# A graph network on one core: relus moved to VectorE, rounds of 12 groups, one row tile each for SyncE and ScalarE

## The chip, the core and the metric

The kernel runs on one core of a Trainium2 chip. A core has TensorE (PE: matmuls, with a separate weight load, PEld), VectorE (DVE), ScalarE (ACT), GpSimd (POOL) and SyncE (SP, which here only issues transfers). ScalarE and SyncE have hardware queues on which they issue DMA transfers; POOL issues indirect gathers. The metric is device time of one execution in microseconds, the median of several runs.

## What is computed

12,500 nodes with 128 features, 212,500 edges sorted by destination, 16 attributes per edge, three layers. After a layer norm with a relu and an encoder matmul, each layer does:

```python
e = edge_attr @ edge_w[l] + edge_b[l]
msg = jax.nn.relu(h_list[l][src] + e)
agg = jax.ops.segment_sum(msg, dst, num_segments=n_nodes)
z = (1.0 + eps[l]) * h_list[l] + agg
z = jax.nn.relu(z @ mlp_w1[l] + mlp_b1[l]) @ mlp_w2[l] + mlp_b2[l]
h_list.append(jax.nn.relu(z))
```

The output is `x + concat(h_list) @ out_w + out_b`. The costly part is `h_list[l][src]`: 212,500 rows of 512 bytes are fetched by index in every layer.

## The kernel before

Edges are cut into tiles of 128 and groups of 4 tiles (`TG`); there are 1661 tiles and 416 groups per layer (`NG`; the last group has one tile). Groups go through a ring of slots in SBUF (`rows`, `RING` = 16 slots), so a *round* is 16 groups and a layer has 26 rounds. All engines walk the groups in order, each with its own instruction stream, and meet through semaphores:

- POOL (L416 to L431, all groups unrolled) issues one indirect gather per tile (L399: 128 rows of `h_table` by `idx`), after the sums of the group that used the slot before (`agg_done`).
- PE makes the edge terms of group k + 2 (`edge_terms`, L669: attributes times edge weights into a PSUM bank of three, `e_ps`), then the window sums of group k (`window_sums`, L673: rows times a one-hot matrix), after its relu (`relued`).
- DVE makes the one-hot matrix (L914), adds an earlier group's window to the aggregate (L924), then adds the edge terms to the rows (`add_terms`, L928, PSUM plus SBUF into SBUF).
- ACT does the relu of the rows in place (L584).

In two groups of a round the fourth tile isn't gathered by POOL. Its 128 rows come one by one through hardware queues, each a DMA of 512 bytes to an address that is first loaded into a register (`row_at`). SP fetches all of group 14 and the first 48 rows of group 13 (L329 to L336, in chunks of 16 addresses); ACT fetches the other 80 rows of group 13, 8 rows after each of ten relus (L568 to L574). SP waits for `agg_done` of the slot in the round before (L338 to L349). All 26 rounds are fetched so.

```python
freed(SHARED_GROUP)
fetch_rows(b, 1, SHARED_GROUP, SHARED_BY_SYNC, shared_fetched)
freed(SYNC_GROUP)
fetch_rows(b, 0, SYNC_GROUP, EP, sync_fetched)
```

The node part runs inside the edge part. Every 8 groups (a half) may take on one *unit* of 512 nodes whose edges are all summed; a table (`unit_at`) says which. Its steps go with groups 1 to 5 of the half: `node_z` and `node_h` on PE, `relu_z` and `relu_h` on ACT (L522 to L536), `node_out` on PE, `node_take` on DVE (L960), `store` on ACT (L546). ACT also loads the attributes of the half after next (L564). A layer's gathers read the table that the layer before stored, so POOL and SP wait at a layer's start until all of it is stored.

Ahead of layer 0 there is a preamble: norm, encoder, the first part of the output product, index tables.

Of the kernel before, what the change touches and what calls it, by code (L numbers as in the profile page):

```python
# [5 lines left out]
P = 128  # L6
D = 128
KE = 16
WIN = 64
TG = 4  # L10
EP = P
HB = 8
RING = 16
UT = 4
UC = UT * P
# [6 lines left out]
SYNC_GROUP, SHARED_GROUP = 14, 13  # L22
SHARED_BY_SYNC = 48
CHUNK = 16
ACT_ROWS = 8
# [4 lines left out]
def gnn_kernel(nc, x_t, src_t, src_g, dst_t, dst_g, ea_t, enc_w, enc_b, edge_w, edge_b, w1, b1, w2, b2,  # L30
# [17 lines left out]
    NB = NGP // HB  # L48
    NBU = NG // HB
# [7 lines left out]
    assert ND * UT + LAST == -(-nodes // P) and NB == -(-NG // HB) and NGP <= P * GR and NI <= NBU  # L57
    assert REST == RING and EP % CHUNK == 0 and SHARED_BY_SYNC % CHUNK == 0
    assert (EP - SHARED_BY_SYNC) % ACT_ROWS == 0 and (EP - SHARED_BY_SYNC) // ACT_ROWS < SHARED_GROUP < SYNC_GROUP < RING - 1

# [7 lines left out]
    with ctx:  # L68
# [11 lines left out]
        rows = sb("rows", [P, RING, TG, D])  # L80
# [120 lines left out]
        sync_fetched = sem("sync_fetched")  # L201
        shared_fetched = sem("shared_fetched")
# [57 lines left out]
        def uses_of_half(half):  # L260
            return NFULL + (REST > half * HB)

# [18 lines left out]

        @block.sync
        def _(sp):
            for part in range(2):
                load_x(sp, part)
            sp.wait_ge(s_zeroed, 4)
            sp.dma_start(attr[0][0:KA - 1, :], ea_t[:, 0:HB * EP]).then_inc(attr_in[0], 16)
            for j in range(TG):
                cols = slice(j * D, (j + 1) * D)
                sp.dma_start(edgew[j * KE:(j + 1) * KE, :, cols], edge_w.rearrange("l k n -> k l n"))\  # L290
                  .then_inc(s_edgew, 16)
                sp.dma_start(edgew[KA - 1:KA, :, cols], edge_b.rearrange("(a l) n -> a l n", a=1))\
                  .then_inc(s_edgew, 16)
            for i in range(NI):
# [10 lines left out]
                if i == 12:  # L305
                    sp.dma_start(idx[0:EP, :], src_t).then_inc(idx_in, 16)
                    for u, k in enumerate((SYNC_GROUP, SHARED_GROUP)):
# [3 lines left out]
                if i == 14:  # L311
                    sp.dma_start(encb[:, :], enc_b).then_inc(s_par, 16)
                    sp.dma_start(b1s[:, :], b1).then_inc(s_par, 16)
                    sp.dma_start(b2s[:, :], b2).then_inc(s_par, 16)
                if i == 16:
# [5 lines left out]
            for l in range(L):  # L321
# [7 lines left out]
                def fetch_rows(b, u, group, count, fetched):  # L329
                    for first in range(0, count, CHUNK):  # L330
                        with ExitStack() as held:
                            at = [held.enter_context(sp.register(f"sync_at{next(named)}")) for _ in range(CHUNK)]
                            sp.load(at, row_at[u:u + 1, bass.ds(b * EP + first, CHUNK)])  # L333
                            for i in range(CHUNK):
                                row = rows[first + i:first + i + 1, group, TG - 1, :]
                                sp.dma_start(row.bitcast(u8), table_row(l, sp, at[i])).then_inc(fetched, 16)  # L336

                def fetch_body(b):  # L338
# [21 lines left out]
                fetch_body(NFULL)  # L360
# [7 lines left out]
        def _(g):  # L368
# [34 lines left out]
            for l in range(L):  # L403
# [12 lines left out]
                for group in range(NG):  # L416
# [3 lines left out]
                    if l == 0 and group == HB:  # L420
                        g.wait_ge(s_ready, 1)
# [3 lines left out]
                    if slot in (SYNC_GROUP, SHARED_GROUP):  # L425
# [8 lines left out]
        def _(act):  # L434
            for s in (hid_ready, h_ready):
                act.sem_inc(s, N0)
# [82 lines left out]
            for l in range(L):  # L519
                load_weights(l)  # L520

                def relu_z(i, cols=UC):  # L522
                    n = i + l * NU
                    for c, ps in enumerate((zh_ps, zt_ps)):
# [551 lines left out]
```

## Time and profile before

| | |
|---|---|
| median of 3 runs | 6138.93 us (6137.88 to 6140.24) |
| profiled execution, its own time | 6141.61 us |
| its span, first to last instruction | 6139.7 us |
| PE, POOL, PEld busy | 4786.1 us (78%), 4595.2 us (75%), 2982.7 us (49%) |
| DVE, ACT busy | 1655.9 us (27%), 985.7 us (16%) |
| moved by DMA | 409.09 MB, 226,647 packets, mean 67 GB/s |
| single-row DMAs on SP, on ACT; gathers on POOL | 13,728; 6240; 4827 |

Times on the trace are microseconds from the span's start. Busy time leaves out instructions that only issue DMAs, wait, load registers or branch, so SP has no busy time at all and ACT's row fetches don't count; what they cost is read from where they start. A row of the timeline gives start, duration, engine, line, operation and in brackets how long the engine was idle before it and what ended that.

### The profile page before, as it was taken

How to read it: one execution, taken by the hardware profiler on the slowest of the kernel's cores; microseconds unless marked ns; L12 is line 12 of the kernel's file. 1: busy time of each engine (PE TensorE's matmuls, PEld its weight loads, DVE VectorE, ACT ScalarE, POOL GpSimd, SP SyncE). 2: the span in 40 equal slices, each digit the busy share in tenths (PEclk: the TensorE clock that was granted, in tenths of full speed). 3: DMA queues.
4: the chain of work that ended last, by engine and by line, in shares of the span. 5: the costliest groups of instructions: out<-in, count | busy, mean ns of one | idle time of the engine just before them, and what ended most of it. 6: DMA issues, size and time to landing. Idle time of an engine off the chain costs nothing.

```text
span 6139.7 us, 99522 instructions
## 1 busy us (share of the span) xinstructions
PE 4786.1 (78%) x14396; PEld 2982.7 (49%) x14397; DVE 1655.9 (27%) x4182; ACT 985.7 (16%) x1583; POOL 4595.2 (75%) x4920
## 2 busy tenths in 40 slices
PE   7877777777777777777777777777777777777777
PEld 5544445444444444444444444444444444444444
DVE  6322222222222222222222222222222222222222
ACT  4111111111111111111111111111111111111111
POOL 6777777777777677777777777767777777777776
PEclk8555555555555555555555555555555555555555
DMA  4222222222222222222222222222222222222222
GB/s 141 64 66 65 65 65 65 65 65 63 65 65 65 63 63 65 66 66 66 66 66 66 64 66 66 66 63 64 65 65 65 63 65 65 65 65 64 65 65 60
DMA packets 226647, 409.09 MB, mean 67 GB/s; under 512 B 102528, under 2 KB 125443, under 8 KB 225459
## 3 DMA queue, kind: packets, MB, share of 16 engines
q0 software_dynamic: 154464, 316.65, 18.1%
q10 hardware_dynamic: 38032, 69.39, 3.7%
q1 hardware_dynamic: 33579, 18.23, 1.0%
q14 instruction: 556, 4.55, 0.2%
q8 instruction: 16, 0.26, 0.0%
HBM read 378.17 MB, written 25.69 MB: 66 GB/s over the span
## 4 chain that ended last, share of the span: by engine, by line
POOL 31%; PE 19%; SPq 16%; issue 16%; DMA 10%; DVE 4%; ACT 3%; ACTq 1%; DVEq 0%; POOLq 0%
POOL rows L399 31%; SPq L336 13%; PE bank L673 11%; DMA rows<-h_table,idx 10%; PE bank L669 6%; SPq L333 4%; DVE rows L928 3%; ACT rows L584 3%; ACTq L574 0%; PE bank L692 0%; PE bank L647 0%; PE bank L694 0%; PE bank L639 0%; PE bank L632 0%; DMA out_acc<-x_t 0%
## 5 line engine op out<-in xcount | busy, mean ns | idle before, releaser
L399 POOL DMA_INDIRECT rows<-h_table,idx x4827 | 4558.3, 944 | 1506.3 <-issue 1327.6
L673 PEld LDWEIGHTS bank<-onehot,rows 128*128 128x128 f32 x9966 | 2069.3, 304 | 2715.1 <-ACT rows L584 2598.0
L673 PE MATMUL bank<-onehot,rows 128*128 128x64 f32 x9966 | 2211.9, 397 | 1302.3 <-ACT rows L584 1296.0
L669 PE MATMUL bank<-edgew,attr 65*128 65x512 f32 x2496 | 2217.2, 1000 | 9.3 <-DMA w2s<-w 9.3
L928 DVE TENSOR_TENSOR rows<-bank,rows 128x512 f32<-128x512 f32 x1248 | 860.7, 690 | 3484.8 <-DMA rows<-h_table,idx 3159.4
L584 ACT ACTIVATE rows<-rows 128x512 f32<-128x512 f32 x1248 | 783.4, 628 | 5047.8 <-DVE rows L928 4832.8
L669 PEld LDWEIGHTS bank<-edgew,attr 65*128 65x128 f32 x2496 | 658.6, 307 | 269.3 <-issue 269.3
L914 DVE TENSOR_TENSOR onehot<-bank,dst_rel 128x256 f32<-128x256 f32 x1248 | 518.3, 415 | 204.8 <-issue 204.8
L924 DVE TENSOR_TENSOR agg_t<-bank,agg_t 128x64 f32 x1248 | 271.4, 217 | 685.1 <-PE bank L673 685.1
L692 PE MATMUL bank<-agg_t,w1s 128*128 (+1 forms) x150 | 149.1, 1098 | 1.5 <-DVE agg_t L924 1.5
L713 PE MATMUL bank<-outw,h_t 128*128 128x128 f32 x588 | 149.2, 397 | 0.7 <-ACT h_t L535 0.7
L700 PE MATMUL bank<-hid,w2s 128*128 128x512 f32 x300 | 145.2, 608 | 0.0
L713 PEld LDWEIGHTS bank<-outw,h_t 128*128 128x128 f32 x588 | 141.9, 325 | 1.4 <-ACT h_t L535 1.4
L694 PE MATMUL bank<-agg_t,w1s 128*128 (+1 forms) x150 | 128.0, 954 | 0.0
L526 ACT ACTIVATE hid<-bank,b1s 128x512 f32<-128x512 f32 (+1 forms) x150 | 94.3, 667 | 22.9 <-PE bank L694 12.3
L694 PEld LDWEIGHTS bank<-agg_t,w1s 128*128 128x128 f32 x150 | 50.5, 337 | 74.9 <-issue 74.4
L700 PEld LDWEIGHTS bank<-hid,w2s 128*128 128x128 f32 x300 | 52.2, 196 | 37.0 <-issue 34.4
L971 DVE TENSOR_TENSOR out_acc<-bank,out_acc 128x512 f32 (+1 forms) x75 | 50.5, 673 | 17.6 <-PE bank L713 17.6
L535 ACT ACTIVATE h_t<-bank,b2s 128x512 f32<-128x512 f32 (+1 forms) x75 | 49.9, 665 | 22.8 <-PE bank L700 22.4
L394 POOL TENSOR_SCALAR rows<-out_acc,rstd,nmr 128x128 f32<-128x128 f32 x75 | 32.3, 448 | 23.7 <-DVE nmr L806 23.7
L965 DVE COPY h_n<-bank 128x512 f32<-128x512 f32 (+1 forms) x50 | 33.7, 674 | 56.4 <-PE bank L710 56.4
L647 PEld LDWEIGHTS bank<-outw,hid 128*128 128x128 f32 x200 | 28.7, 209 | 27.9 <-issue 20.7
(83 smaller groups left out, 472.5 us busy)
## 6 DMA issues: line engine op xcount, KB each, us to landing
rows<-h_table SPq DMA_DIRECT2D x13728, 0.5 KB
rows<-h_table ACTq DMA_DIRECT2D x6240, 0.5 KB
rows<-h_table,idx POOLq DMA_INDIRECT x4827
attr<-ea_t ACTq DMA_DIRECT2D x155, 256.0 KB
h_table<-h_n ACTq DMA_DIRECT2D x48, 256.0 KB
h_table<-rows SPq DMA_DIRECT2D x24, 256.0 KB, 2.8
out<-out_acc ACTq DMA_DIRECT2D x24, 256.0 KB, 2.4
out_acc<-x_t ACTq DMA_DIRECT2D x4, 1280.0 KB, 16.3
```

The lines of the kernel that those rows point to most:

```text
L333: sp.load(at, row_at[u:u + 1, bass.ds(b * EP + first, CHUNK)])
L336: sp.dma_start(row.bitcast(u8), table_row(l, sp, at[i])).then_inc(fetched, 16)
L399: return g.indirect_dma_start(dst, None, h_table[l % 2], bass.IndirectOffsetOnAxis(ap=index, axis=0))
L584: nc.scalar.activation(part, part, ACT.Relu).then_inc(relued, 1)
L669: return nc.tensor.matmul(dst[0:EP, 0:tiles * D], cols, edgew[:, l, 0:tiles * D], start=True, stop=True)
L673: last = nc.tensor.matmul(dst[:, 0:WIN], rows[0:EP, slot, j, :], onehot[0:EP, hot_slot, j, :], start=(j == 0), stop=(j == tiles - 1))
L694: nc.tensor.matmul(zt_ps[:, 0:cols], w1s[:, D:2 * D], moving, start=True, stop=True).then_inc(z_done, 1)
L700: last = nc.tensor.matmul(zh_ps[:, 0:cols], w2s[:, c, :], hid[:, c, 0:cols], start=(c == 0), stop=(c == HC - 1))
L713: last = nc.tensor.matmul(zh_ps[:, j * D:(j + 1) * D], cols[:, j, :], outw[:, l + 1, :], start=True, stop=True)
L914: return v.tensor_tensor(onehot[0:EP, slot, 0:tiles, :], numbers[0:EP, :].unsqueeze(1).broadcast_to([EP, tiles, WIN]), dst_rel[0:EP, bass. ...
L924: return v.tensor_tensor(cols, ps[:, 0:WIN], cols, ALU.add)
L928: return v.tensor_tensor(part, ps[0:EP, 0:tiles * D].rearrange("p (t d) -> p t d", d=D), part, ALU.add)
```

## The change

Five things are changed together.

1. A round has 12 groups in two halves of 6 (`HALVES`); a layer has 34 full rounds and 8 groups more. The `rows` tensor keeps 16 slots for the preamble, of which the rounds use 12.
2. In each full round SP fetches the fourth tile of group 5, all 128 rows, and ACT that of group 11, all 128 rows, in chunks of 32 addresses (`fetch_tile`). The 8 groups at the end of a layer are gathered by POOL alone.
3. The relu of the rows goes from ACT to DVE: DVE adds rows to the edge terms in PSUM (in place), waits for its own add, and writes the relu to the rows in SBUF.
4. The node relus go from ACT to DVE. ACT keeps only transfers in the edge part: it waits for the edge terms of a half, loads that half's attributes for the next round, stores the half's node unit, does the same for the other half, then waits for the sums of group 11 and fetches the next round's rows.
5. In the preamble SP loads both attribute buffers and the edge weights later (at store 18 and stores 19 to 22 of 25 rather than first).

```diff
-HB = 8
-RING = 16
+HALVES = ((0, 6), (6, 6))
+HB = 6
+RING = 12
+SLOTS = 16
-SYNC_GROUP, SHARED_GROUP = 14, 13
-SHARED_BY_SYNC = 48
-CHUNK = 16
-ACT_ROWS = 8
+ROW_GROUPS = (5, 11)
+CHUNK = 32
...
+        def fetch_tile(eng, l, b, u, named):
+            for first in range(0, EP, CHUNK):
+                with ExitStack() as held:
+                    at = [held.enter_context(eng.register(f"row_at{next(named)}")) for _ in range(CHUNK)]
+                    eng.load(at, row_at[u:u + 1, bass.ds(b * EP + first, CHUNK)])
+                    for i in range(CHUNK):
+                        row = rows[first + i:first + i + 1, ROW_GROUPS[u], TG - 1, :]
+                        eng.dma_start(row.bitcast(u8), table_row(l, eng, at[i])).then_inc(fetched[u], 16)
...
-                    freed(SHARED_GROUP)
-                    fetch_rows(b, 1, SHARED_GROUP, SHARED_BY_SYNC, shared_fetched)
-                    freed(SYNC_GROUP)
-                    fetch_rows(b, 0, SYNC_GROUP, EP, sync_fetched)
+                    freed(ROW_GROUPS[0])
+                    fetch_tile(sp, l, b, 0, named)
...
-                    if slot in (SYNC_GROUP, SHARED_GROUP):
+                    if slot in ROW_GROUPS and group < NFULL * RING:
                         tiles = TG - 1
...
                 act.wait_ge(stored, l * NU * 16 + 16)
-                with act.Fori(0, NFULL) as b:
-                    edge_body(b, RING)
-                edge_body(NFULL, REST)
+                fetch_tile(act, l, 0, 1, named)
+                with act.Fori(0, NFULL - 1) as c:
+                    for half, (start, n) in enumerate(HALVES):
+                        wait_apart(act, e_done, c * RING + (l * NG + start + n + S0))
+                        load_attr((c + 1) * RING + start, half, n)
+                        store_unit(c, half)
+                    wait_apart(act, agg_done, c * RING + (l * NG + ROW_GROUPS[1] + 1 + S0))
+                    fetch_tile(act, l, c + 1, 1, named)
...
+                def relu_z(i, cols=UC):
+                    n = l * NU + i
+                    for c, ps in enumerate((zh_ps, zt_ps)):
+                        dve.wait_ge(z_done, n * HC + (c + 1 + N0))
+                        v.tensor_scalar(hid[:, c, 0:cols], ps[:, 0:cols], b1s[:, l * HC + c:l * HC + c + 1], 0.0,
+                                        ALU.add, ALU.max).then_inc(hid_ready, 1)
...
-                        add_terms(k, e_ps[k % NE_PS], tiles).then_inc(summed, 1)
-                        if kk == 4 and groups - half * HB >= HB:
+                        part = rows[0:EP, k, 0:tiles, :]
+                        total = e_ps[k % NE_PS][0:EP, 0:tiles * D].rearrange("p (t d) -> p t d", d=D)
+                        v.tensor_tensor(total, total, part, ALU.add).then_inc(summed, 1)
+                        dve.wait_ge(summed, first_group + (k + 1 + S0))
+                        v.tensor_scalar(part, total, 0.0, None, ALU.max).then_inc(relued, 1)
+                        if kk in (2, 3, 4) and in_full:
                             with dve.If(unit > 0):
-                                node_take(unit_before(unit))
+                                (relu_z, relu_h, node_take)[kk - 2](unit_before(unit))
```

ACT's stream in the edge loop of layer 0, group 1, before (`rows<-h_table` are single rows, `ISA` register work):

```order
L584 ACTIVATE rows<-rows 128x512
L564 ISA
L564 DMA attr<-ea_t 64x1024
L571 ISA
L571 TENSOR_LOAD row_at
L574 DMA rows<-h_table 1x512 x8
L582 REGISTER_ALU
L584 ACTIVATE rows<-rows 128x512
```

And in the same loop's body with the change (L289 to L292 are `fetch_tile`, L541 `load_attr`, L532 the node unit's store):

```order
L541 DMA attr<-ea_t 64x768
L247 ISA
L247 TENSOR_LOAD unit_at
L247 ISA x2
L546 COMPARE_AND_BRANCH
L531 REGISTER_ALU
L532 ISA
L532 DMA h_table<-h_n 128x512
L546 UNCONDITIONAL_BRANCH
L289 ISA
L289 TENSOR_LOAD row_at
L292 DMA rows<-h_table 1x512 x32
```

No relu is left between the fetches; the 128 rows stand together, and the attribute loads and stores stand between one refill and the next.

DVE's stream for group 2 of a round, before:

```order
L914 ISA
L914 TENSOR_TENSOR onehot<-bank,dst_rel 128x256
L980 REGISTER_ALU
L924 ISA
L924 TENSOR_TENSOR agg_t<-bank,agg_t 128x64
L998 REGISTER_ALU
L928 TENSOR_TENSOR rows<-bank,rows 128x512
```

And with the change (L883 the one-hot matrix, L893 the window, L994 the add, L996 the relu, L933 `relu_z` where the half has a node unit):

```order
L883 ISA
L883 TENSOR_TENSOR onehot<-bank,dst_rel 128x256
L969 REGISTER_ALU
L893 ISA
L893 TENSOR_TENSOR agg_t<-bank,agg_t 128x64
L989 REGISTER_ALU
L994 TENSOR_TENSOR bank<-bank,rows 128x512
L996 TENSOR_SCALAR rows<-bank 128x512
L998 COMPARE_AND_BRANCH
L932 ISA
L933 TENSOR_SCALAR hid<-bank,b1s 128x512
L932 REGISTER_ALU
L933 TENSOR_SCALAR hid<-bank,b1s 128x512
```

The add now ends in PSUM and the relu takes it from there to SBUF, and two node relus follow behind a branch.

## Rows read from the trace of the kernel before

**Rows 1.** The page: busy time of the engines, and the group of POOL's gathers

```profile
PE 4786.1 (78%) x14396; PEld 2982.7 (49%) x14397; DVE 1655.9 (27%) x4182; ACT 985.7 (16%) x1583; POOL 4595.2 (75%) x4920
...
L399 POOL DMA_INDIRECT rows<-h_table,idx x4827 | 4558.3, 944 | 1506.3 <-issue 1327.6
```

**Rows 2.** Timeline of POOL in layer 1, first and last of 64 gathers

```profile
3001.27 0.94 POOL L399 DMA_INDIRECT rows<-h_table,idx  x1 [0.31 <-issue]
...
3079.95 0.94 POOL L399 DMA_INDIRECT rows<-h_table,idx  x1 [0.30 <-issue]
```

**Rows 3.** Timeline of POOL between layers 0 and 1

```profile
2079.64 0.94 POOL L399 DMA_INDIRECT rows<-h_table,idx  x1 [0.30 <-issue]
2093.51 0.94 POOL L399 DMA_INDIRECT rows<-h_table,idx  x1 [12.93 <-issue]
```

**Rows 4.** Sources on SP: single rows issued from 208 to 260 and 262 to 336 us

```profile
L336 SPq DMA_DIRECT2D rows<-h_table x128: 224/225/275, 208.7 to 259.3; - x128
...
L336 SPq DMA_DIRECT2D rows<-h_table x176: 224/225/429, 263.9 to 334.7; - x176
```

**Rows 5.** Instructions by line: duration in ns (least/median/most), first and last start

```profile
L333 SPq TENSOR_LOAD <-row_at x858: 972/1143/1620, 100.6 to 6113.6; - x172
...
L571 ACTq TENSOR_LOAD <-row_at x780: 549/722/1232, 134.2 to 6104.7; - x195
...
L574 ACTq DMA_DIRECT2D rows<-h_table x6240: 213/227/564, 134.9 to 6108.0; - x195
...
L564 ACTq DMA_DIRECT2D attr<-ea_t x153: 484/495/582, 138.3 to 6064.7; - x153
...
L248 ACTq TENSOR_LOAD <-unit_at x156: 302/482/575, 128.3 to 6098.3; - x156
...
L546 ACTq DMA_DIRECT2D h_table<-h_n x48: 392/410/419, 244.8 to 4099.9; - x48
```

**Rows 6.** Timeline after SP's last row of a round, layer 0

```profile
260.73 0.69 DVE L928 TENSOR_TENSOR rows<-bank,rows 128x512 f32<-128x512 f32 x1 [15.74 <-DMA rows<-h_table]
...
261.46 0.63 ACT L584 ACTIVATE rows<-rows 128x512 f32<-128x512 f32 x1 [16.27 <-DVE rows L928]
...
262.14 3.68 PE L673 MATMUL bank<-onehot,rows 128*128 128x64 f32 x16 [15.79 <-ACT rows L584]
```

**Rows 7.** Timeline at the start of layer 0: POOL's gathers 1 and 47, first sums

```profile
67.90 1.14 POOL L399 DMA_INDIRECT rows<-h_table,idx  x1 [6.44 <-DMA h_table<-rows]
...
128.39 0.94 POOL L399 DMA_INDIRECT rows<-h_table,idx  x1 [0.30 <-issue]
...
134.63 1.97 PE L673 MATMUL bank<-onehot,rows 128*128 128x64 f32 x8 [0.17 <-ACT rows L584]
```

**Rows 8.** Timeline of SP's and ACT's single rows side by side

```profile
3050.05 7.99 SPq L336 DMA_DIRECT2D rows<-h_table  x20
...
3050.44 2.73 ACTq L574 DMA_DIRECT2D rows<-h_table  x8
```

**Rows 9.** Groups by line on ACT and DVE: busy us, mean ns, idle before

```profile
L584 ACT ACTIVATE rows<-rows 128x512 f32<-128x512 f32 x1248 | 783.4, 628 | 5047.8 <-DVE rows L928 4832.8
L526 ACT ACTIVATE hid<-bank,b1s 128x512 f32<-128x512 f32 (+1 forms) x150 | 94.3, 667 | 22.9 <-PE bank L694 12.3
L535 ACT ACTIVATE h_t<-bank,b2s 128x512 f32<-128x512 f32 (+1 forms) x75 | 49.9, 665 | 22.8 <-PE bank L700 22.4
L928 DVE TENSOR_TENSOR rows<-bank,rows 128x512 f32<-128x512 f32 x1248 | 860.7, 690 | 3484.8 <-DMA rows<-h_table,idx 3159.4
```

**Rows 10.** Timeline: a DVE operation over a gather, from PSUM and from SBUF

```profile
3048.72 0.94 POOL L399 DMA_INDIRECT rows<-h_table,idx  x1 [0.30 <-issue]
...
3049.43 0.68 DVE L965 COPY h_n<-bank 128x512 f32<-128x512 f32 x1
...
1114.88 0.48 DVE L967 TENSOR_SCALAR agg_t<-h_t,eps 128x512 f32 x1
1115.00 1.17 POOL L399 DMA_INDIRECT rows<-h_table,idx  x1 [0.30 <-issue]
```

More of the change, by code:

```diff
@@ L47, in gnn_kernel @@
     NGP = NTE // TG
-    NB = NGP // HB
-    NBU = NG // HB
+    NB = NGP // RING * 2
+    NBU = NFULL * 2 + sum(REST >= start + n for start, n in HALVES)
     L = w1.shape[0]
@@ L327, in far_pass @@
                         sp.dma_start(far_attr[0:KA - 1, :], ea_t[:, bass.ds(g * EP, EP)]).then_inc(f_attr, 16)
[L329 to L336, printed above, removed]
                 def fetch_body(b):
@@ L419, in _ @@
                         g.wait_ge(idx_in, 16)
-                    if l == 0 and group == HB:
+                    if l == 0 and group == 8:
                         g.wait_ge(s_ready, 1)
@@ L568, in fetch_rows @@
-                def fetch_rows(b, first):
-                    with ExitStack() as held:
-                        at = [held.enter_context(act.register(f"act_at{next(named)}")) for _ in range(ACT_ROWS)]
-                        act.load(at, row_at[1:2, bass.ds(b * EP + first, ACT_ROWS)])
-                        for i in range(ACT_ROWS):
-                            row = rows[first + i:first + i + 1, SHARED_GROUP, TG - 1, :]
-                            act.dma_start(row.bitcast(u8), table_row(l, act, at[i])).then_inc(shared_fetched, 16)
@@ L596, in _, with load_attr, store_unit @@
-                act.wait_ge(stored, l * NU * 16 + 16)
-                with act.Fori(0, NFULL) as b:
-                    edge_body(b, RING)
-                edge_body(NFULL, REST)
+                def load_attr(first, half, n):
+                    act.dma_start(attr[half][0:KA - 1, 0:n * EP], ea_t[:, bass.ds(first * EP, n * EP)])\
+                       .then_inc(attr_in[half], 16)
+                def store_unit(b, half):
+                    unit = load_unit(act, b * 2 + half)
+                    with act.If(unit > 0):
+                        (store if l < L - 1 else store_out)(unit_before(unit))
@@ new lines, in _ @@
+                for half, (start, n) in enumerate(HALVES):
+                    act.wait_ge(e_done, (NFULL - 1) * RING + l * NG + start + n + S0)
+                    load_attr(NFULL * RING + start, half, min(n, REST - start))
+                    store_unit(NFULL - 1, half)
+                for half, (start, n) in enumerate(HALVES):
+                    if REST >= start + n:
+                        store_unit(NFULL, half)
+                    if l < L - 1:
+                        act.wait_ge(e_done, NFULL * RING + l * NG + min(start + n, REST) + S0)
+                        load_attr(start, half, n)
@@ L600, in _ @@
                 first = load_left(act)
                 far_passes(act, n_far, far_pass)
-                nodes_left(act, first, node_body)
-                relu_z(ND, LAST * P)
-                relu_h(ND, LAST * P)
+                nodes_left(act, first, store if l < L - 1 else store_out)
                 if l < L - 1:
@@ L740, in edge_body @@
                     for k in range(groups):
-                        half, kk = k // HB, k % HB
-                        if kk == 0 and groups - k >= HB:
+                        half, kk = in_half(k)
+                        in_full = groups >= sum(HALVES[half])
+                        if kk == 0 and in_full:
                             unit = load_unit(pe, b * 2 + half)
```

134 lines of the change are left out of this document (55 added, 79 removed).

## The prediction

> **What bounds the kernel now.** Read first the page's engine shares and the group of the gathers [rows 1]. TensorE has the larger share, 78%, and POOL 75%, so shares decide nothing. But POOL's 4827 gathers (944 ns each) sat idle before them for 1506.3 us, of which 1327.6 "issue", that is, waiting for nothing. 4558.3 + 1506.3 = 6064.6 us is nearly the whole span. The timeline of POOL in the middle of a layer [rows 2] shows why: a gather starts every (3079.95 - 3001.27)/63 = 1.249 us, 0.94 busy and 0.30 its own issue, in a row without a break. The only breaks are at the two ends of layers, 12.9 us idle in the one shown [rows 3], and in the preamble. So the time is: preamble + 4827 gathers x 1.249 + two breaks + a tail. TensorE, VectorE and ScalarE follow POOL; making them faster gives nothing as long as they keep up.
>
> A round of 16 groups before is 62 gathers (two of 64 tiles come by single rows), 77.4 us. In those 77.4 us SP must issue 176 rows, and it is the next limit: early in layer 0, where the consumers were still late, it ended one round at 259.3 us and issued the next from 263.9 to 334.7 [rows 4], so 75.4 us from end to end.
>
> **Part 1: fewer gathers.** Before, each of 26 rounds per layer saves two gathers: 1661 - 52 = 1609 per layer. Now 34 full rounds of 12 groups save two each, and the last 8 groups are gathered whole: 1661 - 68 = 1593. That is 16 x 3 = 48 gathers fewer, 48 x 1.249 = **-59.9 us**, all of it on the path that sets the end. The new round takes POOL 46 x 1.249 = **57.4 us**; everything else must fit into that.
>
> **Part 2: SP's refill of group 5.** A slot has one buffer, so its rows can only start when its last sums are done, and the sums need all its rows. That makes a loop of its own. Before, SP had two slots and went on with one while the other was in use; now it has one. Its length, from rows: 128 rows took SP 50.6 us [rows 4], with seven loads of 16 addresses between them at 1.143 us [rows 5] and some 0.2 around each, so a row costs (50.6 - 7 x 1.34)/127 = 0.325. A load of 32 addresses isn't in the trace: 8 cost ScalarE 0.549 at least and 0.722 in the median, 16 cost SP 1.143 [rows 5]. The steps give 1.7 (a flat start and small steps) to 2.3 (twice the 16); I take 2.0. So 127 x 0.325 + 4 x 2.2 = 50.1. Then the tail [rows 4, 6]: last row issued 259.3, VectorE's add 260.73 (1.4), relu 0.73 later, TensorE's sums 0.68 later, eight matmuls 1.97 [rows 7]: 4.8. The loop is **54.9 us** (53.7 to 56.5 with 1% slower rows), under 57.4 at both ends.
>
> **Part 3: ScalarE's refill of group 11.** The same loop, but ScalarE's queue also turns its loop, loads the attributes of two halves and stores a node unit, all between the last row and the next refill. Rows: 128 x 0.325 = 41.6, plus 0.25 for the first row of each of four chunks (its row says 0.227 median, 0.564 most) 1.0, loads 4 x 2.2 = 8.8: 51.4. Then two attribute issues 2 x (0.495 + 0.2), two unit loads 2 x (0.482 + 0.4), a store of 0.41 + 0.25 in 24 of 34 rounds: 3.6 [rows 5]. The turn of a long loop is bounded by SP's: 263.9 - 259.3 = 4.6 [rows 4], less a load with its surroundings, 1.3, so 3.3, and by nothing from below; I take the middle, 1.6. Sum 51.4 + 3.6 + 1.6 = **56.6 us**; the tail of 4.8 runs beside the last 5.2. Ends: 55.0 (small loads, no turn, then the tail of 4.8 counts) and 59.9 (large loads, turn 3.3, 1% slower rows). This is the weakest number: the margin to 57.4 is 0.8 us, and each us beyond costs 33 rounds x 3 layers = 99 us. That the two queues burst together costs little: 20 SP rows with a load inside took 7.99 us while ScalarE issued 8 in 2.73 [rows 8].
>
> **Part 4: relus on VectorE.** 1248 relus of 0.628 leave ScalarE, and 225 node relus of 0.667 [rows 9]. On VectorE I take 0.69 each, its add of the same tile: 1248 x 0.69 + 225 x 0.67 = 1012 us on top of 1655.9 [rows 1], 43% of the span. A group then needs about 2.4 us of VectorE in 4.79 of POOL: hidden. Without that cover the relu's longer 0.06 us would count once per group, 75 us; a gather's 4.79 us per group covers it. What is queued behind a wait: at group 5 and 11 VectorE stands until 128 rows have landed, and with it the windows and node relus behind; TensorE waits for those, POOL doesn't unless 12 groups lie between.
>
> **Part 5: the ring of 12.** POOL may run only 12 groups ahead. In steady state it needs two. At the start of layer 0 it matters: the first gather is at 67.90, the 47th, which opens group 12, would be at 128.39, but group 0's sums only end at 134.63 + 1.97 = 136.6 [rows 7]. **+8.2 us** (5 to 12, as the preamble's moved loads shift it). Before, group 16 was asked for later, and nothing waited. At the start of layers 1 and 2 SP's tile is there after 51.5 us and POOL's after 23 x 1.249 = 28.7, so the sums are 23 us late, about 5 groups: POOL isn't stopped. In layer 0 the second refill leaves them about 40 us late. That lag falls by 57.4 - 56.6 = 0.8 per round, 26 us in 33 rounds, and by about 1 us per group in the last 8 groups (TensorE flat out needs 78% of a group's time). A rest of 0 to 10 us may stand at the end of layer 0: **+3**.
>
> **Part 6: the rest.** Attributes and edge weights are fetched later on SP, among stores that have gaps; one more step in finding units; the last units' relus change engine with the same length: 0, within 2 us either way.
>
> **Sum.** -59.9 + 8.2 + 3 = -48.7 us. The profiled execution took 6141.6 (span 6139.7), so it would take 6092.9; the median of the runs lies 2.7 lower, at 6138.9, which gives **6090 us**, 0.8% faster. About 0.2% (12 us) is what a measurement of this kernel can tell from no change.
>
> **Rivals.**
> *ScalarE's loop is too long (slower).* Place: from the last row of group 11 to the next wait for its sums. With 59 us, inside the ends of Part 3, the round is 59 and POOL waits: 6087 (the sum without the lag) + 99 x 1.6 + a lag of some 15 = 6260; with 58.2 it is 6087 + 79 + 15 = 6180. The gain without the lag, 51.7 us, is used up by the lag and 0.4 us a round, so the change turns into a loss at a loop of about 57.8 us. For it: two unknowns (turn, load of 32) point up. Against: ScalarE has nothing else to wait for any more. Chance of slower by this: 0.16.
> *It eats the gain.* The same loop at 57.7 to 57.9: 6127 to 6151, no difference. Chance 0.08.
> *The relus slow the gathers (slower).* In the trace a VectorE tensor_scalar that reads and writes SBUF (0.48 us) lies over a gather of 1.17 us in place of 0.94, while a copy from PSUM (0.68) lies over one of 0.94 [rows 10]. The new relu reads PSUM and writes SBUF, like the copy. If it acted like the first, 1248 x 0.23 = +287: 6377. Chance 0.03.
> The Trainium skill ("SBUF — State Buffer", Who interferes with whom) says that tensor_scalar is among the operations that can take the port pair shared with GpSimd, and that the second to come then blocks. By that rule, taken for every relu, the time would be that rival's; "VectorE: DVE Perf Modes" (Why PSUM operands drop a tier) excludes it where an operand lies in PSUM, and the two rows agree with both.
> *POOL's block at the start is hidden, layers end sooner*: 6078. Inside my range.
>
> **Chances.** My forecast and its near cases (both loops under 57.4, or over by a little): 0.73, from 6076 to 6125. No difference 0.08. Slower 0.19 (0.16 + 0.03). Range 6074 to 6150: the forecast's own ends and the no-difference case, 0.81; what lies above is the long loop.
>
> **What would show it.** Right: 4779 gathers, still 1.249 us apart in mid-layer; one wait of POOL of about 8 us near 128 us; the first and last of 128 SP rows some 49 us apart, rounds 57.4 us apart; VectorE near 2670 us busy; ScalarE's next group-11 rows starting just after the sums of group 11. Wrong: POOL idle behind TensorE's sums throughout a layer, rounds above 57.4, with VectorE standing at group 11 for ScalarE's rows (Part 3 failed) or at group 5 for SP's (Part 2), or gathers longer than 944 ns (Part 4).

## The result, and the profile after

The changed kernel takes 6223.4 us (median of 6 runs, 6221.9 to 6225.2) against 6138.8 (6137.7 to 6141.0): ratio 1.0137, 95% interval 1.0124 to 1.015. It is 1.4% slower, where 0.8% faster was forecast; 6223 lies outside the range, between the two times worked out for the rival of the long refill loop (6180 and 6260). The profiled execution took 6216.6 us, its span is 6214.7.

The page of the changed kernel: busy time, the chain that ended last by engine, and three groups (columns as in [rows 1]).

```profile
PE 4578.1 (74%) x14396; PEld 3086.2 (50%) x14397; DVE 2690.8 (43%) x5658; ACT 71.3 (1%) x110; POOL 4552.4 (73%) x4872
...
SPq 38%; ACTq 31%; issue 16%; PE 6%; DMA 6%; DVE 3%; DVEq 0%; ACT 0%; POOL 0%
...
L403 POOL DMA_INDIRECT rows<-h_table,idx x4779 | 4515.9, 945 | 1608.0 <-issue 1420.4
...
L994 DVE TENSOR_TENSOR bank<-bank,rows 128x512 f32<-128x512 f32 x1248 | 866.1, 694 | 1684.7 <-DMA rows<-h_table 1636.9
L996 DVE TENSOR_SCALAR rows<-bank 128x512 f32<-128x512 f32 x1248 | 861.8, 691 | 42.7
```

The 48 gathers are gone, a gather still takes 945 ns, and VectorE is busy as long as forecast. But the chain that ended last now runs through the queues of SyncE and ScalarE (SPq and ACTq, 38% and 31%), and the add of VectorE stood 1636.9 us for single rows. POOL's waits (total, times, longest) and its timeline at the ends of the layers tell how that reaches the end:

```profile
POOL rows L403 <- PE bank L639: 98.2, 123, 9.8
POOL rows L403 <- DMA h_table<-h_n: 82.4, 2, 48.1
```

```profile
1021.05 0.94 POOL L403 DMA_INDIRECT rows<-h_table,idx  x1 [1.51 <-PE bank L639]
...
2119.47 0.96 POOL L403 DMA_INDIRECT rows<-h_table,idx  x1 [0.30 <-issue]
2168.55 0.94 POOL L403 DMA_INDIRECT rows<-h_table,idx  x1 [48.13 <-DMA h_table<-h_n]
...
4157.43 0.95 POOL L403 DMA_INDIRECT rows<-h_table,idx  x1 [0.31 <-issue]
4192.67 0.94 POOL L403 DMA_INDIRECT rows<-h_table,idx  x1 [34.29 <-DMA h_table<-h_n]
...
6180.64 0.95 POOL L403 DMA_INDIRECT rows<-h_table,idx  x1 [0.30 <-issue]
```

First to last gather, layer by layer, and the breaks between (before, after, difference; us):

| stretch | before | after | |
|---|---|---|---|
| first gather of layer 0 | 67.9 | 64.7 | -3.2 |
| gathers of layer 0 | 2011.7 | 2054.7 | +43.0 |
| break | 13.9 | 49.1 | +35.2 |
| gathers of layer 1 | 2007.8 | 1988.9 | -18.9 |
| break | 15.9 | 35.2 | +19.3 |
| gathers of layer 2 | 2007.9 | 1988.0 | -19.9 |
| last gather to the end | 14.6 | 34.1 | +19.5 |

The sum is 75.0, the difference of the spans (6214.7 - 6139.7). Layers 1 and 2 run at POOL's pace and each give back the 19 to 20 us of its 16 gathers; but the consumers are 20 us further behind POOL than before when POOL ends, and that stands in the breaks. In layer 0 POOL itself is stopped by a full ring, once in every round: 9.8 us the first time, 0.5 the second, then 1.4 to 2.5 us each time (1.51 at 1021).

**Layers 1 and 2: two loops of 57.7 us.** SyncE's rows of two rounds (count, duration, first and last start), and the timeline after the last one of the first round:

```profile
L292 SPq DMA_DIRECT2D rows<-h_table x128: 224/225/308, 2749.5 to 2797.4; - x128
...
L292 SPq DMA_DIRECT2D rows<-h_table x128: 224/225/392, 2807.3 to 2855.3; - x128
```

```profile
2801.56 0.70 DVE L994 TENSOR_TENSOR bank<-bank,rows 128x512 f32<-128x512 f32 x1 [8.56 <-DMA rows<-h_table]
...
2802.29 0.69 DVE L996 TENSOR_SCALAR rows<-bank 128x512 f32<-128x512 f32 x1
...
2803.04 1.97 PE L639 MATMUL bank<-onehot,rows 128*128 128x64 f32 x8 [8.74 <-DVE rows L996]
```

From the first row of one round to the first of the next it is 2807.3 - 2749.5 = 57.8 us. Issuing 128 rows with their loads takes 47.9, as forecast. Then the last row, issued at 2797.4, lets VectorE go at 2801.56: 4.2 us (median 4.1 in layer 1, 4.0 in layer 2), where [rows 4, 6] showed 1.4. Most of that is the row's *landing*, the time from its issue until its semaphore counts it (median 3.9 in layer 1). Relu (0.73), sums (0.75 and 1.97) and the next load come at their forecast price. Over the rounds from the fourth to the last of layer 1, SyncE's period is 57.73 us and ScalarE's 57.74; POOL's round is 57.4.

**Layer 0: ScalarE's loop of 59 us.** ScalarE's rows of two rounds, VectorE's add of group 11 between them, and the branch at the end of ScalarE's pass (L551) with the instruction behind it, in layer 0 and in layer 1:

```profile
L292 ACTq DMA_DIRECT2D rows<-h_table x128: 227/228/479, 1017.4 to 1066.2; - x128
...
L292 ACTq DMA_DIRECT2D rows<-h_table x128: 217/226/500, 1075.9 to 1124.4; - x128
```

```profile
1070.13 0.70 DVE L994 TENSOR_TENSOR bank<-bank,rows 128x512 f32<-128x512 f32 x1 [18.26 <-DMA rows<-h_table]
```

```profile
L551 ACTq COMPARE_BRANCH  x1: 50/50/50, 1066.5 to 1066.5; - x1
L551 ACTq FUSED_REGOPS  x1: 56/56/56, 1069.2 to 1069.2; - x1
...
L551 ACTq COMPARE_BRANCH  x1: 45/45/45, 2822.1 to 2822.1; - x1
L551 ACTq FUSED_REGOPS  x1: 50/50/50, 2822.4 to 2822.4; - x1
...
L541 ACTq DMA_DIRECT2D attr<-ea_t x2: 487/507/527, 1069.5 to 1071.6; - x2
```

A round of 58.5 us here (59.07 in the mean of the layer): 48.8 of rows, then 9.7. From the branch to the instruction behind it are 2.7 us in layer 0 and 0.3 in layer 1, on the same line; then come two attribute issues, the unit loads (in two rounds of three a store, some 0.5 more) and a load of 2.0. The landing takes 3.9 of the same 9.7 (1066.2 to 1070.13), sums and load the rest. So in layer 0 two paths of about the same length close ScalarE's loop, and SyncE's follows it.

### The profile page after: what moved, and what is told of

Read it like the earlier page. It is cut to its first block, busy times and chain, and to the rows that moved or that the text cites. A ratio compares the mean times of both kernels' runs of the same rounds, so it can differ in the third digit from the quotient of the medians.

```text
span 6214.7 us, 110828 instructions
## 1 busy us (share of the span) xinstructions
PE 4578.1 (74%) x14396; PEld 3086.2 (50%) x14397; DVE 2690.8 (43%) x5658; ACT 71.3 (1%) x110; POOL 4552.4 (73%) x4872
## 4 chain that ended last, share of the span: by engine, by line
SPq 38%; ACTq 31%; issue 16%; PE 6%; DMA 6%; DVE 3%; DVEq 0%; ACT 0%; POOL 0%
SPq L292 31%; ACTq L292 24%; SPq L289 8%; ACTq L289 6%; DMA rows<-h_table 5%; PE bank L639 3%; DVE bank L994 1%; DVE rows L996 1%; PE bank L635 1%; PE bank L613 0%; ACTq L247 0%; PE bank L605 0%; ACTq L541 0%; PE bank L666 0%; PE bank L658 0%
## 5 line engine op out<-in xcount | busy, mean ns | idle before, releaser
L639 PEld LDWEIGHTS bank<-onehot,rows 128*128 128x128 f32 x9966 | 2157.5, 306 | 2628.1 <-DVE rows L996 1875.6
L639 PE MATMUL bank<-onehot,rows 128*128 128x64 f32 x9966 | 2102.1, 387 | 1582.1 <-DVE rows L996 1565.7
L635 PE MATMUL bank<-edgew,attr 65*128 65x512 f32 x2496 | 2243.4, 1016 | 8.5 <-DMA w2s<-w 8.4
L994 DVE TENSOR_TENSOR bank<-bank,rows 128x512 f32<-128x512 f32 x1248 | 866.1, 694 | 1684.7 <-DMA rows<-h_table 1636.9
L996 DVE TENSOR_SCALAR rows<-bank 128x512 f32<-128x512 f32 x1248 | 861.8, 691 | 42.7
L635 PEld LDWEIGHTS bank<-edgew,attr 65*128 65x128 f32 x2496 | 677.1, 313 | 323.4 <-issue 323.4
L883 DVE TENSOR_TENSOR onehot<-bank,dst_rel 128x256 f32<-128x256 f32 x1248 | 518.5, 415 | 390.2 <-issue 390.2
L893 DVE TENSOR_TENSOR agg_t<-bank,agg_t 128x64 f32 x1248 | 275.8, 221 | 919.1 <-PE bank L639 912.5
L933 DVE TENSOR_SCALAR hid<-bank,b1s 128x512 f32<-128x512 f32 (+1 forms) x150 | 111.0, 740 | 309.3 <-PE bank L658 254.5
L941 DVE TENSOR_SCALAR h_t<-bank,b2s 128x512 f32<-128x512 f32 (+1 forms) x75 | 55.5, 740 | 95.6 <-PE bank L666 95.6
L660 PEld LDWEIGHTS bank<-agg_t,w1s 128*128 128x128 f32 x150 | 50.4, 336 | 74.9 <-issue 74.4
L960 DVE TENSOR_TENSOR out_acc<-bank,out_acc 128x512 f32 (+1 forms) x75 | 51.1, 681 | 49.8 <-PE bank L679 49.5
L613 PE MATMUL bank<-outw,hid 128*128 128x128 f32 x200 | 29.6, 297 | 17.6 <-DVE out_acc L875 11.2
```

Of the source, the lines that this page charges most:

```text
L635: return nc.tensor.matmul(dst[0:EP, 0:tiles * D], cols, edgew[:, l, 0:tiles * D], start=True, stop=True)
L639: last = nc.tensor.matmul(dst[:, 0:WIN], rows[0:EP, slot, j, :], onehot[0:EP, hot_slot, j, :], start=(j == 0), stop=(j == tiles - 1))
L660: nc.tensor.matmul(zt_ps[:, 0:cols], w1s[:, D:2 * D], moving, start=True, stop=True).then_inc(z_done, 1)
L883: return v.tensor_tensor(onehot[0:EP, slot, 0:tiles, :], numbers[0:EP, :].unsqueeze(1).broadcast_to([EP, tiles, WIN]), dst_rel[0:EP, bass. ...
L893: return v.tensor_tensor(cols, ps[:, 0:WIN], cols, ALU.add)
L994: v.tensor_tensor(total, total, part, ALU.add).then_inc(summed, 1)
```

## Experiments

Three theories. **Theory 1**: the two refill loops are longer than POOL's round because rows land late and the relu and the sums lie behind the landing; whatever is over 57.4 us is paid, whatever is under costs nothing. **Theory 2**: ScalarE's own queue is too long. **Theory 3**: the relus on VectorE cost the time, through gathers or through the groups. All kernels are the changed one with one edit, unless said otherwise; each ratio is to the kernel before on the same chip.

**Own buffers.** Rows land in the two unused slots, VectorE adds them apart, and the refill waits for that add:

```diff
-                        row = rows[first + i:first + i + 1, ROW_GROUPS[u], TG - 1, :]
+                        row = rows[first + i:first + i + 1, RING + u, TG - 1, :]
...
-                            wait_apart(sp, agg_done, b * RING + before)
+                            wait_apart(sp, row_free[0], b + l * NFULL)
...
+                            v.tensor_tensor(total[:, TG - 1, :], total[:, TG - 1, :], rows[0:EP, RING + u, TG - 1, :],
+                                            ALU.add).then_inc(row_free[u], 1)
```

> The changed kernel with one edit: the 128 single rows of SyncE and of ScalarE land in two slots of the ring tensor that the rounds don't use (12 and 13), VectorE adds them to the fourth tile's terms by an add of their own, and the refill waits for that add and no longer for the group's sums. Theory 1 (the loops of the refills are too long because the rows' landing is late and the relu and the sums lie behind it): SyncE's loop loses the relu (0.73), the step to the sums (0.68) and the eight matmuls (1.97), so 57.7 falls to about 54.4 us, below POOL's 57.4; ScalarE's falls from 57.7 (59.0 in layer 0) until its own queue bounds it, at 57 to 58. POOL is the bound again in the layers, the breaks between layers fall from 49 and 35 us to about 16 to 25: 6090 to 6130 us. Theory 2 (ScalarE's own queue, its attribute loads, stores and loop turn, is what makes the loop too long): its rounds stay at 57.7 or more, 6200 to 6225 us. Theory 3 (the relus on VectorE hold the groups up, whatever the loops do): unchanged, 6223 us.

Measured: 6167.3 us, ratio 1.0047 (1.003 to 1.0064), between the theories. SyncE's rows of two rounds in layer 1 with the add between, then ScalarE's in layer 0:

```profile
L293 SPq DMA_DIRECT2D rows<-h_table x128: 224/225/388, 2331.6 to 2379.7; - x128
...
2384.30 0.30 DVE L994 TENSOR_TENSOR bank<-bank,rows 128x128 f32<-128x128 f32 x1 [4.40 <-DMA rows<-h_table]
...
L293 SPq DMA_DIRECT2D rows<-h_table x128: 224/225/380, 2386.9 to 2435.0; - x128
...
L293 ACTq DMA_DIRECT2D rows<-h_table x128: 217/218/468, 1070.1 to 1118.5; - x128
...
L293 ACTq DMA_DIRECT2D rows<-h_table x128: 234/235/522, 1128.2 to 1178.0; - x128
```

In layer 1 the landing is as late as before (4.6), but the loop is 55.3, the lag is worked off, and the break after layer 1 and the end after layer 2 fall to 13.0 and 14.0 us. In layer 0 ScalarE's loop stays at 58.1 (58.9 in the mean), the break after it at 49.5: there theory 2 holds.

**SyncE alone.** ScalarE fetches no rows; POOL gathers group 11 whole:

```diff
-                    if slot in ROW_GROUPS and group < NFULL * RING:
+                    if slot == ROW_GROUPS[0] and group < NFULL * RING:
...
-                    fetch_tile(act, l, c + 1, 1, named)
```

> The changed kernel, but the fourth tile of group 11 is gathered by POOL and ScalarE fetches no rows: 102 gathers more, 4881, and 47 in a round (58.7 us). Both theories of the landing expect POOL as the bound, 6087 + 102 x 1.249 = 6214 us, with breaks between layers of about 16 us. They differ in SyncE's rows: if the two queues hold each other up, the time from a row's issue to its landing stays near 1.0 to 1.3 us within a chunk of 32 and the last of 128 rows lands 1.4 to 1.6 us after its issue, as in the kernel before; if the long chunk alone makes the backlog, the time still grows within the chunk and the last row lands 3.5 to 4 us after its issue.

Measured: 6218.6 us (two runs, 6212.9 to 6224.3), 1.0129 (1.0108 to 1.0149), as expected of 102 gathers more. SyncE's rows of two early rounds of layer 0, in which it is still the limit, with the add between:

```profile
L292 SPq DMA_DIRECT2D rows<-h_table x128: 224/225/289, 433.1 to 480.5; - x128
...
482.35 0.70 DVE L991 TENSOR_TENSOR bank<-bank,rows 128x512 f32<-128x512 f32 x1 [10.80 <-DMA rows<-h_table]
...
L292 SPq DMA_DIRECT2D rows<-h_table x128: 224/225/286, 488.1 to 535.6; - x128
```

Last row to add 1.8 us, loop 55.0: the 54.9 of Part 2, with chunks of 32. By the landing events the last of 128 rows lands 1.6 us after its issue (median of layer 1), against 3.9 in the changed kernel. So long chunks alone don't make the landing late.

**One gather a group.** Three quarters of the gathers are left out (those tiles keep old data), everything else stays:

```diff
+                    by_gather = tiles if l == 0 and group < RING else 1
+                    if tiles > by_gather:
+                        g.inc_swdge_sem([gathered[slot]], [16 * (tiles - by_gather)], mode="add")
-                    for t in range(group * TG, group * TG + tiles):
+                    for t in range(group * TG, group * TG + by_gather):
```

> The changed kernel with only the first tile of a group gathered (the other tiles keep what was there, after the first 12 groups), so three quarters of the gathers are left out and POOL is no bound; every wait, row fetch, add, relu and sum stays. It shows whether the late landing needs the gathers. If the two queues hold each other up: SyncE's last row still lands 3.0 to 3.9 us after its issue, the loops stay at 57.7 to 59 and the time at about 102 x 58.3 + 24 groups at TensorE's pace of 3.7 us + preamble and breaks of some 150 us = 6150 to 6250 us. If the gathers make the landing late: 1.4 to 1.6 us, loops of 55 to 56.5, 5900 to 6050 us.

Measured: 6144.9 us, 1.0009 (0.9998 to 1.0019), which I had put down to the other case: the time missed, the landing didn't. SyncE's rows of a round in layer 1 and the add:

```profile
L292 SPq DMA_DIRECT2D rows<-h_table x128: 224/225/278, 2945.0 to 2992.6; - x128
...
2994.49 0.70 DVE L997 TENSOR_TENSOR bank<-bank,rows 128x512 f32<-128x512 f32 x1 [2.23 <-DMA rows<-h_table]
```

1.9 us, with both queues at work (the landing itself 1.7 in the median): the rows are late only when two queues of rows and all gathers run together. The loops are then 56.7 and 57.0 in layer 1, but ScalarE's is 58.7 in layer 0 with early landings: its own queue. ScalarE's loop, which I hadn't priced for this run, is then longer than SyncE's in all layers and gives the time.

**Chunks of 16.**

```diff
-CHUNK = 32
+CHUNK = 16
```

> The changed kernel with addresses loaded 16 at a time in place of 32: eight loads per tile and no more than 16 rows in an unbroken run. By the rows of the kernel before, eight loads of 16 take 8 x 1.34 = 10.7 us against 4 x 2.2 = 8.8: +1.9 us of issue per tile. Theory 1 with a backlog that a pause drains: the last row lands 1.4 to 2.0 us after its issue in place of 3.8, so the loop comes out at 57.4 to 57.8 us and the time at 6190 to 6230 us. If the landing is late whatever the chunks: the loop is 59.6 and the time about 6223 + 100 x 1.9 = 6400 us.

Measured: 6485.5 us, 1.0566 (1.0548 to 1.0583); I expected 6190 to 6230. SyncE's rows of a round in layer 1 and the add:

```profile
L292 SPq DMA_DIRECT2D rows<-h_table x128: 224/225/310, 2418.9 to 2469.3; - x128
...
2472.23 0.70 DVE L994 TENSOR_TENSOR bank<-bank,rows 128x512 f32<-128x512 f32 x1 [4.62 <-DMA rows<-h_table]
```

The landing got earlier by a third only (last row to add 2.9), and the issue became longer by 2.5 on SyncE (50.4) and by 3 to 4 on ScalarE; loops of 61.2 and 61.5 us in layer 1. A miss of size: 2 us more in a round in layers 0 and 2 and 3.4 to 3.8 in layer 1 cost 262 us. Not all of it is the price of the loads: in layer 1 ScalarE's branch at the end of a pass now takes 2.7 us in place of 0.24 (medians), and its own queue becomes the longer path there, as in layer 0.

**Eight rows together.** The last 8 of the 128 rows come in one transfer (of the table's first 8 rows), which shortens both refills and changes no wait:

```diff
+                count = min(CHUNK, EP - TOGETHER - first)
...
+            last = rows[EP - TOGETHER:EP, ROW_GROUPS[u], TG - 1, :]
+            eng.dma_start(last.bitcast(u8), h_bytes[l % 2][0:TOGETHER * D * 4].rearrange("(a d) -> a d", a=TOGETHER))\
+               .then_inc(fetched[u], 16)
```

> The changed kernel, but the last 8 of the 128 rows of each tile come in one transfer (of the table's first 8 rows, so the sums of those edges are not the reference's); everything else, waits and gathers too, stays. It shortens both refills by a known amount, 7 rows x 0.325 and a load of 24 in place of 32, about 2.7 us. Theory 1 (a loop costs what it is over 57.4 us, and nothing below): the loops fall from 57.7 to 55.0 in layers 1 and 2 and from 59.0 to 56.3 in layer 0, POOL is the bound there, the breaks after layers 0, 1 and 2 fall to 14 to 30 us: 6085 to 6115 us. If something else than the length of the loops costs the time: over 6150 us.

Measured: 6097.6 us, 0.993 (0.9914 to 0.9947). SyncE's timeline of a round in layer 1, and POOL's at the end of layer 0:

```profile
2261.47 45.40 SPq L294 DMA_DIRECT2D rows<-h_table  x120
2306.92 0.28 SPq L296 DMA_DIRECT2D rows<-h_table  x1
2316.93 13.29 SPq L294 DMA_DIRECT2D rows<-h_table  x34
```

```profile
2069.95 0.96 POOL L408 DMA_INDIRECT rows<-h_table,idx  x1 [0.30 <-issue]
2091.70 0.94 POOL L408 DMA_INDIRECT rows<-h_table,idx  x1 [20.78 <-DMA h_table<-h_n]
```

A loop of 55.5 in layer 1 and 56.7 in layer 0 (mean), and a time 8 us from the one that had been forecast for the change: 2.2 to 2.4 us off a round are worth 126 us, since the loop crosses 57.4. In layers 1 and 2 the shorter refill is all that changed in the loops; in layer 0 ScalarE's branch at the end of a pass also fell, from 2.6 us to 0.26 (medians), so there the shorter refill isn't the only difference.

**Rounds of 13** (halves of 6 and 7, 50 gathers a round):

```diff
-HALVES = ((0, 6), (6, 6))
-HB = 6
-RING = 12
+HALVES = ((0, 6), (6, 7))
+HB = 7
+RING = 13
```

> The changed kernel with rounds of 13 groups (halves of 6 and 7; 31 full rounds and 13 groups in a layer), same row groups. POOL's round is 50 gathers, 62.4 us, longer than either loop. Theories 1 and 2 (a loop over 57.4 us costs its excess in every round, a loop under the round costs nothing): POOL is not stopped in the layers, the breaks fall to about 16 us, and there are 18 gathers more than with 12 groups: 6087 + 22 - 4 (the ring is longer at the start) = 6105 us, between 6095 and 6120. Theory 3 (the relus on VectorE): over 6200 us.

Measured: 6107.6 us, 0.9948 (0.9931 to 0.9964), breaks of 14.3 and 13.6. With 5 us more in a round the same refills cost nothing.

**The relus alone**, in the kernel before (rounds of 16); ScalarE keeps its wait and its fetches, VectorE does add and relu of the rows as in the change. The node relus stay on ScalarE.

```diff
-                        nc.scalar.activation(part, part, ACT.Relu).then_inc(relued, 1)
...
+                        v.tensor_tensor(total, total, part, ALU.add).then_inc(summed, 1)
+                        dve.wait_ge(summed, first_group + (k + 1 + S0))
+                        v.tensor_scalar(part, total, 0.0, None, ALU.max).then_inc(relued, 1)
```

> The kernel before (rounds of 16, SyncE and ScalarE share the row tiles as before) with one part of the change alone: the relu of the rows on VectorE, its add in PSUM. The node relus stay on ScalarE. If the relus on VectorE cost nothing as long as POOL bounds the time: 6139 us, within 0.2%, gathers of 944 ns. If they hold up gathers or groups: by 0.23 us per relu 287 us more, 6426; by the longer operation alone (0.06 us a group) 6200.

Measured: 6138.7 us, 0.9999 (0.9989 to 1.0008). Theory 3 falls for the relus of the rows; the node relus are on VectorE in the two runs before, and POOL bounds the layers there all the same.

**Relu from SBUF**: the add writes the rows, the relu works on them in place.

```diff
-                        v.tensor_tensor(total, total, part, ALU.add).then_inc(summed, 1)
+                        v.tensor_tensor(part, total, part, ALU.add).then_inc(summed, 1)
...
-                        v.tensor_scalar(part, total, 0.0, None, ALU.max).then_inc(relued, 1)
+                        v.tensor_scalar(part, part, 0.0, None, ALU.max).then_inc(relued, 1)
```

> The changed kernel, but VectorE's add writes the rows in SBUF and the relu works in place there, so that both its operands lie in SBUF. In the kernel before one tensor_scalar of that kind lay over a gather of 1.17 us in place of 0.94. If each relu of that form holds a gather up by 0.23: a round of POOL is 57.4 + 12 x 0.23 = 60.2 us, longer than the loops, the mean gather 1.0 us, and the time about 6450 us. If it holds up none: the relu is a little shorter than 0.69 and the loops with it, 6190 to 6225 us.

Measured: 6205.6 us (two runs), 1.0107 (1.0087 to 1.0127), inside the second case, but not for its reason alone. The page's group of the gathers:

```profile
L403 POOL DMA_INDIRECT rows<-h_table,idx x4779 | 4555.5, 953 | 1572.5 <-issue 1419.5
```

39.6 us more of gathers, 0.03 us per relu in place of 0.23, against a relu of 0.455 in place of 0.691, which shortens the loops. In layers 1 and 2 POOL's round becomes 46 x 1.258 = 57.9, longer than the loops of 57.6, and the break after layer 1 and the end after layer 2 fall to 15.2 and 15.7 us: that gives back more than the gathers cost. The Trainium skill ("SBUF — State Buffer", Who interferes with whom) names tensor_scalar among the operations that can take the port pair shared with GpSimd, and the second to come then blocks. The trace agrees in direction: the gathers get longer (953 ns) where both operands lie in SBUF and not (945) where one lies in PSUM; it is a small cost here.

**Towards a better kernel.** Three steps on top of the own buffers: SyncE loads the attributes; three rounds in one pass of both loops; and in layer 0 POOL gathers the first round whole, so that the queues' first rows are those of round 1 (with two rounds in a pass there).

```diff
+                        next_attr(0)
+                        fetch_tile(sp, l, b, 0, named, lambda: next_attr(1))
...
-                with act.Fori(0, NFULL - 1) as c:
+                with act.Fori(0, (NFULL - 1) // 3) as c3:
+                    for j in range(3):
+                        c = c3 * 3 + j
...
-                    if slot in ROW_GROUPS and group < NFULL * RING:
+                    if slot in ROW_GROUPS and (RING if l == 0 else 0) <= group < NFULL * RING:
```

> The kernel of the run with own buffers, and besides SyncE loads the next round's attributes (first half ahead of its rows, second half ahead of its last 32), so that ScalarE's loop keeps only the unit stores and its rows. In layer 0 of the run with own buffers ScalarE's rounds stayed at 59 us although the sums had left the loop: its last row was followed by 3.4 us of loop turn, 2.55 of two attribute issues, a store and a load, 10 us in all, against 7 to 8 in layers 1 and 2. If ScalarE's own queue is what is left: its loop loses about 2.5 us in layer 0 (56.5), SyncE's gains two issues (about 56), both are under 57.4, POOL is hardly stopped in layer 0 after the first rounds, the break after layer 0 falls from 49.5 to 15 to 35 us: 6090 to 6125 us. If the landing of the rows is what holds ScalarE in layer 0: no change from 6167 us.

> The kernel of the run with attributes on SyncE, with three rounds in one pass of SyncE's and ScalarE's loops in place of one, so that their loop turns come once in three rounds. In the changed kernel ScalarE's branch at the end of a pass takes 2.67 us in layer 0 and 0.24 in layer 1. If that turn is what is left over 57.4 in layer 0 (57.9 in the run before): its rounds fall by about 1.5 us to 56.4, the lag is worked off by 1 us a round, the break after layer 0 falls from 47 to 15 to 25 us: 6090 to 6112 us. If it isn't (the landing holds the loop, or the turn hides behind it): 6130 to 6137 us.

> As the run with three rounds in a pass (two in layer 0), and in layer 0 POOL gathers all tiles of the first round, so that SyncE's first rows (from 101 us on) and ScalarE's (from 129 on) are those of round 1, which POOL reaches at 154 and 185 us. Two gathers more, 2.5 us. If layer 0 is slow only because its first refills come late and its loops of 57 to 58 us never work that lag off: POOL is not stopped in layer 0 after its first round, all breaks are about 14 us: 65 + 8 + 3 x 1592 x 1.249 + 2.5 + 3 x 14 = 6083 us, between 6078 and 6095. If layer 0's loops are over 57.4 whatever the start: 0.5 us x 33 more, 6100 us, or 6136 if the lag comes back in full.

Measured: 6136.4 us (0.9996, 0.9986 to 1.0005), 6108.9 (0.9948, 0.9932 to 0.9965) and 6095.3 (0.9926, 0.9909 to 0.9943). POOL's first gather of layer 1 in the first two, and its wait for the table in the third:

```profile
2130.82 0.94 POOL L413 DMA_INDIRECT rows<-h_table,idx  x1 [45.71 <-DMA h_table<-h_n]
```

```profile
2105.43 0.94 POOL L414 DMA_INDIRECT rows<-h_table,idx  x1 [34.68 <-DMA h_table<-h_n]
```

```profile
POOL rows L418 <- DMA h_table<-h_n: 32.7, 2, 20.3
```

The first missed: layer 0's loops came down from 58.9 only to 58.0 (SyncE) and 57.9 (ScalarE), since the attribute issues now lengthen SyncE's path and the last row still lands 3.4 to 4.4 us after its issue (medians); ScalarE is still held by its own queue there, as it finds its wait already ended in 32 rounds of 33, and its rows take 50.1 us, 1.0 more than with the own buffers alone. Two turns in three saved brought them to 57.3 and 57.0, just under the round, less than the 56.4 that I expected, so the lag at the end of layer 0 shrank by 11 us only, though the time is inside the range. Without the late start there is less of a lag to work off: POOL is stopped once in layer 0 (6.7 us), the wait behind it falls to 20.3 us, not to the 14 expected, with loops of 57.5. The time is at the upper end of the 6078 to 6095 expected, and this is the fastest kernel here, 0.7% faster than before.

## Why the prediction was wrong

- **Part 1** (fewer gathers, -59.9): right. 4779 gathers, 945 ns, 1988.9 and 1988.0 us in layers 1 and 2, 19 to 20 less than before.
- **Part 2** (SyncE's loop, 54.9): issue and loads right (47.9 + 2.0 measured, 50.1 forecast), relu, sums and matmuls right. The term that failed is the tail's first step, last row to add: 1.4 taken, 4.0 to 4.1 measured (medians of layers 2 and 1); the loop is 57.7. The 1.4 was read where SyncE fetched while ScalarE issued only bursts of 8 rows. The sentence that two queues at once cost little [rows 8] rested on issue times. Issue did stay as fast as forecast; it was the landing that gave way. With ScalarE silent the loop is 55.0.
- **Part 3** (ScalarE's loop, 56.6): wrong by two terms. In layers 1 and 2 the path through the landing bounds it (57.7); I had let the tail of 4.8 run hidden beside ScalarE's own 5.2. In layer 0 its own queue is 58.7 even with early landings, inside my ends: from the last row to the first attribute issue it is 3.3 us there, the upper end of 0 to 3.3 where I took the middle (0.9 in layers 1 and 2).
- **Part 4** (relus on VectorE): right; 2690.8 us busy against 2670, gathers not longer, and the relus alone change nothing.
- **Part 5** (ring of 12): the block at the start is there, 9.8 us against 8.2, and so is a lag of some 20 us in layers 1 and 2 (23 forecast). That the lag falls by 0.8 us a round rested on loops under 57.4, and fell with them. It stays, and at a layer's end it is paid in full. In the sum: layer 0 takes 2054.7 where 2011.7 - 20.0 + 11.2 = 2002.9 was forecast (+51.8); the break behind it +35.2, the next +19.3, the end +19.5, the start -3.2. That is 122.6 of the 123.7 us by which the span missed (6214.7 against 6092.9 - 1.9).
- **Rivals.** The long refill loop is what happened, at a chance of 0.16. It named ScalarE and the right price, 59 us; what it had wrong is that SyncE's loop is as long in two layers, that the landing and not only the turn makes it so, and that 59 us hold in one layer, so the time is 6223 and not 6260. The relus that slow the gathers are excluded by gathers of 945 ns and the run with the relus alone.

A margin of 0.8 us of 57.4, on a sum with an unmeasured overlap, was worth 0.73 only if the overlap was free. The overlap of two full row queues with all gathers was nowhere in the trace of before, and it should have had its own two ends.

What is shown: the landing is late when two queues of rows and all gathers run together, and not when either is taken away; loops over the round are paid, loops well under it are not. What stays open is what holds the rows up. The trace's DMA packets narrow it: the last row's packet (SyncE, medians of layer 1) ends 1.7 us after its issue, 1.0 with ScalarE's rows left out and 0.9 with a quarter of the gathers, while the semaphore counts it after 3.9, 1.6 and 1.7. So only 0.7 to 0.8 of the 2.2 to 2.3 us more stand ahead of the packet's end, and 1.3 to 1.6 between that and the semaphore's count. The Trainium skill ("DMA: Bandwidth & Descriptors", Why a DMA increments its semaphore by 16 and not by 1) says that a transfer's shape sets on how many DMA engines it runs, one for a [1, 1] shape, and that transfers of SyncE's and ScalarE's queues take the lowest-numbered. The trace has each row as one element of 512 bytes in one packet and each gather as 16 packets of 4096 bytes, which fits. By that rule all rows of both queues meet a share of every gather on one engine. That agrees with both runs, but no run here shows which engine a row used.

## What to carry to other kernels

A refill that waits for the consumer of the same buffer is a loop: add up issue, landing, every operation behind it and the queue's own turn, and compare with the round of the bounding engine; a few tenths over are paid in each round or as a lag at the next barrier. A loop well under is free; one just under is too short to be paid itself, but hardly works off a lag from the start (loops of 57.0 and 57.3 in layer 0 left a break of 35.6 us). Release the buffer at the first reader (here an add of its own), not at the last. Read the time from issue to landing, and read it under the load that the change creates: two engines whose issue isn't disturbed can still disturb each other's landing.

## What had not been expected of the hardware

Single-row transfers of 512 bytes: with one such queue beside the gathers the last of 128 lands 1.6 us after its issue, with two queues and a quarter of the gathers 1.7, with two queues and all gathers 3.9 (medians of layer 1, SyncE), though the 16 DMA engines are busy a quarter of the time by the page. A load of 32 addresses costs 2.03 us on SyncE and 2.17 on ScalarE (medians), and [rows 5] have 1.14 for 16 and 0.72 for 8, so four times the addresses cost about three times as long:

```profile
L289 SPq TENSOR_LOAD <-row_at x408: 1873/2033/2157, 99.3 to 6135.9; - x136
...
L289 ACTq TENSOR_LOAD <-row_at x408: 1943/2168/2469, 127.1 to 6159.7; - x136
```

And the same backward branch of a long loop took 2.6 us in one layer's copy of the loop and 0.24 in the others' (medians, ScalarE). The trace's DMA packets go with it: in each of the 32 turns of layer 0 one packet of 8192 bytes of the instruction queue starts 0.9 to 1.2 us after the branch, in none of the 64 turns of layers 1 and 2. The Trainium skill ("Runtime: NRT & Kernel Launch", Instruction fetch mechanics) has a taken branch wait for a fetch when its target isn't loaded; the trace agrees. Which copy is hit changes with the code: with chunks of 16 it was also ScalarE's in layer 1 and SyncE's in layer 0, with eight rows together none. So an edit to the loops can move a turn by 2.3 us beside what it is meant to do.
